# LayerNorm statistics moved from VectorE to ScalarE in the first layer, with some evacuations reordered

### What does this kernel compute?

```python
def first_layer(x, weight, ids, gamma, beta, w1, b1, w3, b3):
    h = einsum('bij,bkj->bik', x, weight[ids])       # a 1024 x 1024 matrix per batch
    mu = mean(h, -1)
    var = mean(square(h - mu), -1)
    h = (h - mu) * rsqrt(var + 1e-5) * gamma + beta  # the LayerNorm
    h = fake_quant(h) @ fake_quant(w1).T + b1        # rows rounded to 127 steps
    h = gelu(h)
    return x + fake_quant(h) @ fake_quant(w3).T + b3
# second layer: a linear layer with low-rank parts, three small heads,
# 50 Sinkhorn iterations per token, a branch product and a mix of four streams
```

### What does the change do?

VectorE's two statistics instructions per tile, their aggregation and a memset are taken out. ScalarE's copy from PSUM now adds up each row as it copies; `statistics` makes the negative mean from that sum and then squares the centred tile into a scratch tile, adding up the squares. VectorE's next instruction makes the variance from this. In ScalarE's list `statistics` gets places of its own; `evac_T(s-1, 0, 1)` and the two `pair_high` of the next step now stand ahead of the rounding `quant1(s-1, 1)`; at the start `evac_l0(0, ..)` stands ahead of the evacuations of the last two w1 blocks. On TensorE one transpose is moved in step 5 alone.

```diff
             def evac_l0(s, t):
...
                 nc.scalar.activation(hbuf[t][:, :].rearrange("p (b n) -> p b n", b=2), PS[:, 2 * t:2 * t + 2, :],
-                                     ACT.Copy).then_inc(l0_evac, 1)
+                                     ACT.Copy, accum_out=lnst[:, t, 1:2]).then_inc(l0_evac, 1)
+
+            def statistics(s, t):
+                j = NTOK * s + t
+                act.wait_ge(l0_evac, j + 1)
+                nc.scalar.activation(lnst[:, t, 0:1], lnst[:, t, 1:2], ACT.Copy, scale=-1.0 / D).then_inc(ln_mean, 1)
+                act.wait_ge(ln_mean, j + 1)
+                wait(act, x1_st[t], 16 * (s - 1))
+                nc.scalar.activation(ln_sq(s, t)[:, :], hbuf[t][:, :], ACT.Square, bias=lnst[:, t, 0:1],
+                                     accum_out=lnst[:, t, 10:11]).then_inc(ln_var, 1)
...
             for m in range(KC):
+                if m == KC - 2:
+                    evac_l0(0, 0)
+                    evac_l0(0, 1)
+                    statistics(0, 0)
                 evac_stage(m)
...
-            evac_l0(0, 0)
-            evac_l0(0, 1)
             ln_root(0, 0)
+            statistics(0, 1)
             quant1(0, 0)
...
                 ln_root(s - 1, 1)
-                quant1(s - 1, 1)
                 evac_T(s - 1, 0, 1)
                 pair_high(s + 1, 0)
                 pair_high(s + 1, 1)
+                quant1(s - 1, 1)
...
                 evac_l0(s, 1)
+                if s != NB - 1 and s != HEADS_1:
+                    evac_T(s - 1, 0, 3)
+                statistics(s, 0)
                 if s == NB - 1:
                     evac_xT(0, 1)
+                    statistics(s, 1)
                     return
...
-                evac_T(s - 1, 0, 3)
                 if s == GUEST - 1:
                     split_hi(2)
                 gelu(s - 1, 1)
                 ln_root(s, 0)
                 quant2(s - 1, 1)
+                statistics(s, 1)
...
                 if s == HEADS_2:
                     composites_2()
+                    transposes(s - 2, 1, 3)
                     l0(s, 1)
...
             def centre(s, t):
...
-                dve.wait_ge(l0_evac, NTOK * s + t + 1)
-                nc.vector.bn_stats(bnst[:, t, 0:6], h[:, 0:H2]).then_inc(ln_step, 1)
-                nc.vector.bn_stats(bnst[:, t, 6:12], h[:, H2:D]).then_inc(ln_step, 1)
-                dve.wait_ge(ln_step, k + 2)
-                nc.vector.memset(lnst[:, t, 10:11], 0.0)
-                nc.vector.bn_aggr(lnst[:, t, 0:2], bnst[:, t, :]).then_inc(ln_step, 1)
-                dve.wait_ge(ln_step, k + 3)
-                nc.vector.tensor_scalar(lnst[:, t, 2:3], lnst[:, t, 1:2], LN_EPS, None, ALU.add).then_inc(ln_step, 1)
+                dve.wait_ge(ln_var, NTOK * s + t + 1)
+                nc.vector.tensor_scalar(lnst[:, t, 2:3], lnst[:, t, 10:11], 1.0 / D, LN_EPS, ALU.mult, ALU.add).then_inc(ln_step, 1)
...
-            centre(1, 0)
             range_w1(0, 1)
+            centre(1, 0)
```

More of the change, by code:

```diff
@@ L174, in adaln_ffn @@
         qT = [sa(f"qT{t}", [P, KC, P], BF16) for t in range(NTOK)]
-        bnst = sa("bnst", [P, NTOK, 12], F32)
         lnst = sa("lnst", [P, NTOK, 12], F32)
@@ L247, in adaln_ffn @@
         whi_done, wlo_done, l0_pair, l0_evac = sem("whi_done"), sem("wlo_done"), sem("l0_pair"), sem("l0_evac")
+        ln_mean, ln_var = sem("ln_mean"), sem("ln_var")
         ln_step, ln_sqrt, q1_done, q2_done = sem("ln_step"), sem("ln_sqrt"), sem("q1_done"), sem("q2_done")
@@ L282, in adaln_ffn, with ln_sq @@
         NST = 3 * KC
-        LN_OPS = 13
+        LN_OPS = 10
+        def ln_sq(s, t):
+            return (gbuf if s == 0 else x1buf)[t]
         G_OPS = 3
@@ L629, in evac_l0 @@
                 nc.scalar.activation(hbuf[t][:, :].rearrange("p (b n) -> p b n", b=2), PS[:, 2 * t:2 * t + 2, :],
-                                     ACT.Copy).then_inc(l0_evac, 1)
+                                     ACT.Copy, accum_out=lnst[:, t, 1:2]).then_inc(l0_evac, 1)
[7 more added lines that the diff above has]
+                                     accum_out=lnst[:, t, 10:11]).then_inc(ln_var, 1)
             def ln_root(s, t):
                 j = NTOK * s + t
-                act.wait_ge(ln_step, LN_OPS * j + 4)
+                act.wait_ge(ln_step, LN_OPS * j + 1)
                 nc.scalar.activation(lnst[:, t, 3:4], lnst[:, t, 2:3], ACT.Sqrt).then_inc(ln_sqrt, 1)
@@ L673, in _ @@
                         act.dma_start(vecs[:, v, :], src.to_broadcast([P, D])).then_inc(bias_ld, 16)
-            evac_l0(0, 0)
-            evac_l0(0, 1)
             ln_root(0, 0)
+            statistics(0, 1)
             quant1(0, 0)
             evac_scales(0, V_SW1)
+            ln_root(0, 1)
             evac_T(0, 0, 1)
@@ L681, in _ @@
             evac_stage(KC + 1)
-            ln_root(0, 1)
             quant1(0, 1)
@@ L697, in _ @@
             evac_scales(1, V_SW3)
+            statistics(1, 0)
+            quant2(0, 1)
             ln_root(1, 0)
-            quant2(0, 1)
+            statistics(1, 1)
             act.dma_start(w24[:, :, :], head_w).then_inc(misc_ld, 16)
@@ L1128, in step_a @@
                 product(s - 2, 0, 3)
-                transposes(s - 2, 1, 3)
                 if s != HEADS_2:
+                    transposes(s - 2, 1, 3)
                     l0(s, 1)
@@ L1393, in centre @@
             def centre(s, t):
-                k = LN_OPS * (NTOK * s + t)
                 h = hbuf[t]
-                dve.wait_ge(l0_evac, NTOK * s + t + 1)
-                nc.vector.bn_stats(bnst[:, t, 0:6], h[:, 0:H2]).then_inc(ln_step, 1)
-                nc.vector.bn_stats(bnst[:, t, 6:12], h[:, H2:D]).then_inc(ln_step, 1)
-                dve.wait_ge(ln_step, k + 2)
-                nc.vector.memset(lnst[:, t, 10:11], 0.0)
-                nc.vector.bn_aggr(lnst[:, t, 0:2], bnst[:, t, :]).then_inc(ln_step, 1)
-                dve.wait_ge(ln_step, k + 3)
-                nc.vector.tensor_scalar(lnst[:, t, 2:3], lnst[:, t, 1:2], LN_EPS, None, ALU.add).then_inc(ln_step, 1)
+                dve.wait_ge(ln_var, NTOK * s + t + 1)
+                nc.vector.tensor_scalar(lnst[:, t, 2:3], lnst[:, t, 10:11], 1.0 / D, LN_EPS, ALU.mult, ALU.add).then_inc(ln_step, 1)
                 nc.vector.scalar_tensor_tensor(out=h[:, :], in0=h[:, :], scalar=lnst[:, t, 0:1], in1=vecs[:, V_GAMMA, :],
-                                               op0=ALU.subtract, op1=ALU.mult).then_inc(ln_step, 1)
+                                               op0=ALU.add, op1=ALU.mult).then_inc(ln_step, 1)
             def normalise(s, t):
@@ L1413, in normalise @@
                 nc.vector.reciprocal(lnst[:, t, 4:5], lnst[:, t, 3:4]).then_inc(ln_step, 1)
-                dve.wait_ge(ln_step, k + 6)
+                dve.wait_ge(ln_step, k + 3)
                 nc.vector.tensor_scalar(lnst[:, t, 5:6], lnst[:, t, 4:5], lnst[:, t, 4:5], lnst[:, t, 2:3],
                                         ALU.mult, ALU.mult).then_inc(ln_step, 1)
-                dve.wait_ge(ln_step, k + 7)
+                dve.wait_ge(ln_step, k + 4)
                 nc.vector.tensor_scalar(lnst[:, t, 5:6], lnst[:, t, 5:6], -0.5, 1.5, ALU.mult, ALU.add).then_inc(ln_step, 1)
-                dve.wait_ge(ln_step, k + 8)
+                dve.wait_ge(ln_step, k + 5)
                 nc.vector.tensor_scalar(lnst[:, t, 6:7], lnst[:, t, 5:6], lnst[:, t, 4:5], None, ALU.mult).then_inc(ln_step, 1)
-                dve.wait_ge(ln_step, k + 9)
+                dve.wait_ge(ln_step, k + 6)
                 nc.vector.scalar_tensor_tensor(out=h[:, :], in0=h[:, :], scalar=lnst[:, t, 6:7], in1=vecs[:, V_BETA, :],
                                                op0=ALU.mult, op1=ALU.add).then_inc(ln_step, 1)
-                dve.wait_ge(ln_step, k + 10)
+                dve.wait_ge(ln_step, k + 7)
                 nc.vector.tensor_reduce(lnst[:, t, 7:8], h[:, :], AX.X, ALU.max, apply_absolute_value=True).then_inc(ln_step, 1)
-                dve.wait_ge(ln_step, k + 11)
+                dve.wait_ge(ln_step, k + 8)
                 nc.vector.tensor_scalar(lnst[:, t, 8:9], lnst[:, t, 7:8], 1.0 / QMAX, Q_FLOOR,
                                         ALU.mult, ALU.max).then_inc(ln_step, 1)
-                dve.wait_ge(ln_step, k + 12)
+                dve.wait_ge(ln_step, k + 9)
                 nc.vector.reciprocal(lnst[:, t, 9:10], lnst[:, t, 8:9]).then_inc(ln_step, 1)
@@ L1491, in _ @@
             scale_w1(0, 1)
+            range_w1(0, 1)
             centre(1, 0)
-            range_w1(0, 1)
             def rows_low():
```

### What did one profiled run look like?

The page is one execution under the profiler, slowest core; times in us unless marked ns, Lnnn a source line. Parts: engine busy times, 40 slices in busy tenths (PEclk is TensorE's granted clock), DMA queues, the critical chain, the costliest instruction groups (busy, mean ns, idle before and its releaser), DMA issues.

```text
span 766.7 us, 10357 instructions
## 1 busy us (share of the span) xinstructions
PE 708.3 (92%) x3267; PEld 477.5 (62%) x3292; DVE 556.1 (73%) x1933; ACT 374.5 (49%) x650; POOL 78.8 (10%) x57
## 2 busy tenths in 40 slices
PE   8988999999999899988998999999999993999957
PEld 5434445646537456444655888887888872667646
DVE  4567886989861888795955413407899998999985
ACT  1244736455542454724643643536434532799614
POOL 0200500202020011562021000000000000000000
PEclk9999999999999999999999999999999997899979
DMA  7996345547734334646032213023033067757206
GB/s 299 408 412 241 99 175 185 209 142 284 283 131 153 129 124 139 245 153 234 27 138 94 83 46 124 36 89 124 1 126 114 11 234 242 230 176 236 91 1 219
DMA packets 52477, 124.35 MB, mean 162 GB/s; under 512 B 6211, under 2 KB 31939, under 8 KB 46920
## 3 DMA queue, kind: packets, MB, share of 16 engines
q1 hardware_dynamic: 51128, 120.96, 44.4%
q10 hardware_dynamic: 1296, 2.74, 1.0%
HBM read 97.96 MB, written 25.72 MB: 161 GB/s over the span
## 4 chain that ended last, share of the span: by engine, by line
PE 59%; DVE 31%; ACT 6%; issue 3%; DMA 1%; SPq 0%; ACTq 0%; DVEq 0%
PE PS L1180 19%; PE PS L987 14%; PE PS L1064 10%; DVE kprod L1708 4%; DVE ksum L1712 4%; DVE hbuf L1405 2%; PE PS L1168 2%; DVE hbuf L1423 2%; DVE ka L1715 2%; DVE kb L1715 2%; PE PS L1332 2%; PE PS L1098 2%; PE PS L975 2%; DVE lnst L1426 2%; PE PS L996 2%
## 5 line engine op out<-in xcount | busy, mean ns | idle before, releaser
L987 PE MATMUL PS<-w_raw,x_raw 128*128 128x512 f32 x320 | 141.6, 595 | 3.3 <-ACT hbuf L629 2.8
L987 PEld LDWEIGHTS PS<-w_raw,x_raw 128*128 128x128 f32 x320 | 59.4, 190 | 71.6 <-issue 71.6
L1180 PE MATMUL PS<-w_hi,xT_hi 128*128 128x512 f32 x256 | 102.8, 402 | 0.0
L1180 PE MATMUL PS<-w_hi,xT_lo 128*128 128x512 f32 x256 | 100.3, 392 | 0.0
L1180 PE MATMUL PS<-w_lo,xT_hi 128*128 128x512 f32 x256 | 100.1, 391 | 0.0
L1522 DVE TENSOR_TENSOR xT_lo<-PS,xT_hi 128x512 fp32r<-128x512 f32 x32 | 20.5, 682 | 66.0 <-ACT xT_hi L735 66.0
L1712 DVE TENSOR_REDUCE ksum<-kprod 128x16 f32<-128x64 f32 x392 | 66.3, 211 | 0.0
L573 POOL TENSOR_TENSOR xres<-xres,vecs 128x1024 f32<-128x1024 f32 x16 | 42.4, 2671 | 225.3 <-DMA xres<-x_tok_dram 225.3
L1064 PE MATMUL PS<-w1q,qT 128*128 128x512 bf16 x244 | 57.6, 386 | 8.5 <-ACT qT L659 8.1
L1064 PE MATMUL PS<-w3q,qT 128*128 128x512 bf16 x243 | 56.6, 379 | 2.7 <-ACT qT L659 1.9
L659 ACT ACTIVATE qT<-PS,round_c 128x1024 bf16<-128x1024 f16 x32 | 35.3, 1104 | 41.0 <-PE PS L996 41.0
(11 more groups left out here) (207 smaller groups left out, 1364.0 us busy)
## 6 DMA issues: line engine op xcount, KB each, us to landing
w_raw<-cond_w_dram SPq DMA_DIRECT2D x31, 1024.0 KB, 5.5
x_raw<-x_tr_dram SPq DMA_DIRECT2D x32, 256.0 KB, 6.4
stage<-w_dram SPq DMA_DIRECT2D x16, 512.0 KB, 16.5
xres<-x_tok_dram SPq DMA_DIRECT2D x8, 1024.0 KB, 8.2
x_scratch<-x1buf SPq DMA_DIRECT2D x16, 512.0 KB, 6.5
x1n<-x_scratch SPq DMA_DIRECT2D x16, 512.0 KB, 6.6
y_scratch<-y SPq DMA_DIRECT2D x16, 512.0 KB, 3.4
stage<-base_w_nat_dram SPq DMA_DIRECT2D x8, 512.0 KB, 8.6
```

The costliest lines, as they stand in the source:

```text
L987: mm = pe.matmul(PS[:, 2 * t + h, :], x_raw[pr][:, c, t * P:(t + 1) * P], w_raw[pr][:, c, h * H2:(h + 1) * H2], start=(pr == 0 and c == 0) ...
L1180: pe.matmul(PS[:, 2 * t + h, :], xx[:, c, t * P:(t + 1) * P], ws[c // 2][:, c % 2, h * H2:(h + 1) * H2], start=(c == 0 and xx is xT_hi and ...
```

### How fast was the old version?

| What | Value |
|---|---|
| median of three runs | 770.88 us |
| profiled execution: time, span | 768.54 us, 766.7 us |
| TensorE matmul busy, whole span | 708.3 us (92%) |
| VectorE busy, whole span | 556.1 us (73%) |
| ScalarE busy, whole span | 374.5 us (49%) |
| TensorE, VectorE, ScalarE busy, 0 to 400 us | 376.1, 292.4, 187.0 us |
| TensorE busy, 121 to 162 us (one step) | 39.58 of 41 us |
| TensorE busy, 248 to 308 us | 54.55 of 60 us |
| TensorE busy, 308 to 356 us | 43.60 of 48 us |
| granted TensorE clock, mean | 0.978 |

### What did the forecast say?

TensorE, nearly full through the first layer, was taken as the bound, with only its waits to win back. The terms 6 + 2 + 2 - 2 = 8 us gave 763 us, with a range of 756 to 769.

### Did it help?

The kernel now needs 2.5% less time.

The kernel with the change took 750.01 us (median of four runs, 749.17 to 751.13) beside 771.03 us for the kernel before: ratio 0.9753, 95% interval 0.9716 to 0.9789, or 19 us by the ratio and 21 us by the medians. The forecast was 763 us with 756 to 769 as its range, so the way was right and the gain more than twice what was forecast.

A forecast was written before the change was run, and what follows sets the result against it.

The forecast's parts named there:

- the copy ahead of the rounding: In each first-layer step, the w1 product's copy put before the rounding that waits for VectorE's LayerNorm: about 6 of 9.9 us back.
- the second wait at the start: TensorE's 2.7 us wait for a VectorE rounding in the start: VectorE's shorter list gives about 2 us of it.
- What bounds the kernel: First layer: TensorE's matmuls busy 376 of the first 400 us, so only its waits, some 24 us at most, can be won.
- the batch copies that now lead: At the start, the batch copy now leading gives about 2 of TensorE's 2.8 us wait for the batch product's first copy.
- The charge for ScalarE's sums: First tile of each batch waits for ScalarE's sums; centring and GELU about 1 us later per step, 2 us charged to TensorE.
- The way out named for a slower kernel: Squares ahead of GELU and second rounding delay w3 copies; six steps each lose 1.5 us more than reordering gives; near 775 us.

### Why the forecast had the way right and the size wrong

**The main cause.** The time fell by 19 to 21 us because TensorE waits far less in the first layer: its waits between 36 and 375 us fell from 19.5 to 4.5 us. About 3 us more came from two stretches at its low clock that it no longer met. The larger part comes from the places of items in ScalarE's list. With all new places and the statistics still on VectorE the kernel took 753.9 us, with the statistics moved and every item in its old place 761.7 us, with both 750.0 us, against 769 to 771 us before. So the places give about 15.5 us, the moved statistics alone about 8, and on top of the places about 4. They overlap, since both cure the waits for the copy for the w1 product, which stood behind a rounding, which stood behind VectorE: these were 7.5 us before, none with the new places and 1.1 us with the moved statistics alone.

**The step that failed.** The forecast weighed moving the statistics, past the start of the kernel, as a cost of 2 us: ScalarE's sums would come later, and VectorE's shorter list would give nothing there. Measured on top of the places it was a gain of 3.9 us, 5.9 of the 12 us by which the sum fell short. The other two terms that were too small are the copy ahead of the rounding (6 us, measured 8.0 to 9.4) and the second wait at the start (2 us for VectorE's shorter list; what gave it was a moved square root, 4.4 to 4.5 us).

**What bounds the kernel: right but for the clock.** The forecast said that only TensorE's waits, some 24 us in the first 400 us, could be won back. TensorE's idle time in the first layer fell by 16.0 us, from 22.2 to 6.2 us. The other 2.8 us of the 18.9 us came out of its busy time, which the forecast, like the note under the table of the profile before, took for fixed: it held two stretches at the low clock.

**The copy ahead of the rounding: right in kind, too small.** The forecast took 6 us from this, out of 9.9 us of waits for copies; 7.5 us of these were for this copy, in five waits, and the rest for the copy for the w3 product. Moved alone, the rounding took the kernel from 770.2 to 760.8 us, 9.4 us by the medians and 8.0 by the ratio, whose interval (3.4 to 12.6 us) holds the 6. The trace says more: all 7.5 us are gone, 1.2 us of waits for VectorE before the same products stand in their place, and all waits of TensorE together are 6.8 us less. The longest of the five, 2.8 us, also had a stretch at the low clock behind it, about 1.3 us, that the forecast left out; how much of the 9.4 us that is stays open, as the profiled execution with this one move met two such stretches of its own at the start. ScalarE and TensorE's copy before, around 300 us of the kernel before:

```profile
302.02 1.24 ACT L639 ACTIVATE hbuf<-hbuf,round_c,lnst 128x1024 f32<-128x1024 f32 x1 [4.77 <-DVE lnst L1431]
303.17 1.09 ACT L659 ACTIVATE qT<-PS,round_c 128x1024 bf16<-128x1024 f16 x1
```

and after the change:

```profile
284.45 1.11 ACT L672 ACTIVATE qT<-PS,round_c 128x1024 bf16<-128x1024 f16 x1 [2.21 <-PE PS L1019]
287.01 1.24 ACT L652 ACTIVATE hbuf<-hbuf,round_c,lnst 128x1024 f32<-128x1024 f32 x1 [1.45 <-DVE lnst L1448]
```

Before, ScalarE idled 4.77 us for VectorE with the copy queued behind, and TensorE waited 1.1 us for that copy; now the copy waits only for the transposes. A list worked strictly in order is also what the Trainium skill states for ScalarE, VectorE and GpSimd ("PSUM — Partial Sum Buffer", Engine vs sequencer instructions: "strict FIFO"); the two pairs of lines agree with it for ScalarE.

**The start: the sum was short and one cause was wrong.** The forecast gave 2 us to the batch copies that now lead. With these and some smaller moves beside the copy ahead of the rounding the kernel took 758.4 us, against 760.8 us with that copy's move alone. The 2.4 us are within the noise, but the trace bears them out: TensorE's wait for the first batch copy fell from 2.8 to 0.3 us. The forecast gave 2 more us to VectorE's shorter list, for the wait of 2.7 us before a VectorE rounding. That step is wrong. With the statistics moved and all items in their old places the 2.7 us wait was still there. It went when a 0.2 us square root was moved ahead of three ScalarE copies that wait for TensorE, with VectorE's statistics as they were, and the kernel then took 764.9 us against 769.5 us. The root's move stood in the change, but neither the account of the change nor the forecast named it.

**The charge for ScalarE's sums, and the gain that was left out.** The forecast took off 2 us because VectorE and the GELU would wait for the squares. Two comparisons take the two sides apart. With the new places, adding ScalarE's statistics while VectorE still did its own took the kernel from 753.9 to 755.0 us: a charge of 1.1 us, not clear of noise. Taking VectorE's own away then gave 755.0 to 750.0 us, 5.0 us. The net is a gain of 3.9 us (753.9 to 750.0 us, measured at different times; the intervals of the ratios overlap, the single times don't). The traces agree: TensorE's 2.7 us wait for a second rounding, at 319 us, and its 1.8 us wait for VectorE, at 251 us, both there with the places alone, are gone after the change. The forecast priced neither. The longer one is more than the 1.6 us of the statistics: behind them VectorE's centring pass met a GpSimd instruction and took 4.49 us, and without them it ran ahead of that instruction in 1.27 us. How much of the 3.9 us is the length of the list and how much this meeting, which hangs on where the two fall, no run separates.

**The sum.** Forecast 6 + 2 + 2 - 2 = 8 us. Measured: 9.4 for the copy ahead of the rounding, 2.4 for the start copies and small places, 4.4 for the roots, 3.9 for the statistics on top. That is 20.2 us, where the whole change measured 19 by the ratio and 21 by the medians. These four are the steps between five kernels in a row, so they must add up to nearly the whole and are no check of it. A check is the root moved alone in the kernel before, which gave 4.5 us where it gave 4.4 with the other places. The way out named for a slower kernel, late copies for the w3 products, isn't seen: waits for these copies were 1.9 us before the change and are 1.0 us after it.

### What carries over to other kernels?

Where engines work their lists in order, look at every item that waits for another engine and ask what stands behind it that was ready: one moved line gave 8 to 9 us here, and a 0.2 us item 4.5 us. Price a change of several moves by every wait on the bounding engine, each followed back through the lists, not only by the wait its title speaks of. Read small moves in a diff as carefully as large ones, and before splitting a change by experiment check that each half holds no item of the other.

### What did the runs show of the hardware that was not expected?

- A wait of TensorE near 3 us was often followed by a stretch at the lower of its two clock levels (1.2 of 2.4 GHz) that cost another 1.3 to 1.7 us: in the eleven traces, between 36 and 375 us, eleven of fourteen waits of 2.7 to 2.9 us were. With VectorE's statistics beside ScalarE's, a 2.9 us wait stood in the first of these windows and the low clock in the second:

```profile
312.00:320.00 8.00, 5.06 (x27) 2.20 (x26) 7.75 (x11) 3.19 (x5) 8.00 (x3) 1.00 0.93 363
320.00:330.00 10.00, 10.00 (x27) 4.29 (x25) 9.79 (x12) 5.12 (x6) 3.12 (x2) 0.83 0.13 50
```

  Not each such wait was followed by one: two of 2.8 and 2.7 us at the start of the kernel before were not, while the 2.8 us wait at 262 us was. In the kernel before one stretch came at 238 us with no long wait before it, behind the small matmuls of the heads. In the kernel after none is left between 40 and 360 us.
- VectorE's passes with two large inputs took up to 5.61 us instead of about 1.3 us while GpSimd was splitting the second layer's weights. In the kernel before, VectorE and GpSimd, in order of time:

```profile
340.30 5.61 DVE L1405 SCALAR_TENSOR_TENSOR hbuf<-hbuf,lnst,vecs 128x1024 f32<-128x1024 f32 x1
340.32 4.51 POOL L567 TENSOR_TENSOR w_lo<-w_raw,w_hi 128x2048 fp32r<-128x2048 f32 x1 [6.88 <-ACT w_hi L612]
```

  The Trainium skill states a lock for this, on a pair of ports that VectorE, with both inputs in SBUF, and GpSimd, reading SBUF, share, held for a whole instruction ("SBUF — State Buffer", SBUF: two separate sides); these two lines fit it, as the pass ended 1.1 us after the split, and so do a pass of 4.49 us and a split of 4.51 us in the kernel with the places alone, where the split had begun 1.1 us ahead and the pass again ended 1.1 us after it. In the pair here VectorE is recorded as the first by 0.02 us and was still the one that took longer, so these lines don't show what decides between the two, and no run here tests it. The centring pass, 1.73 us on average before (L1405), took 1.28 us after (L1422), as it no longer fell together with a split:

```profile
L1422 DVE SCALAR_TENSOR_TENSOR hbuf<-hbuf,lnst,vecs 128x1024 f32<-128x1024 f32 x16 | 20.4, 1275 | 0.0
```

  On this line that is 7 us less busy time (27.6 to 20.4 us), and nothing that the change took out itself. The passes of other lines still met splits after the change.
